# Up weights of nine single tiles copied into a ring at fixed addresses

### Which function is being tuned?

```python
h = jnp.einsum('bsd,ehd->bseh', xn, w_up)
val, gate = jnp.split(h, 2, axis=-1)
h = val * jax.nn.silu(gate)
y = jnp.einsum('bseh,edh->bsed', h, w_down)
yk = jnp.take_along_axis(y, ids[..., None], axis=2)
out = jnp.sum(yk * c[..., None], axis=2)
```

### What was edited?

The two f32 staging buffers `stage_u0` and `stage_d0`, which are no longer used when the single tiles come, get fixed places, and a ring `near` of four slots lies over them. A slot holds the up weights of one group (high and low part, two halves of the contraction, up to 512 columns) in f16. VectorE copies each group of the nine single tiles from `wall` into the ring, three or four groups ahead, after the `hid` operation and the `low` of a group, and reads the expert's number from the table once per tile. TensorE waits for the copy and takes the up weights from the ring; it no longer reads the number for the up weights of these tiles. The down weights still come from `wall`.

```diff
-        stage_u0 = sb("stage_u0", [P, KD, NUP])
-        stage_d0 = sb("stage_d0", [P, KH, D])
+        near0 = (nc.sbuf_base + 31) // 32 * 32
+        stage_u0 = nc.alloc_sbuf_tensor_at("stage_u0", [P, KD, NUP], F32, offset=near0)
+        stage_d0 = nc.alloc_sbuf_tensor_at("stage_d0", [P, KH, D], F32, offset=near0 + KD * NUP * 4)
+        near = nc.alloc_sbuf_tensor_at("near", [P, 4, 2 * KD, 4 * P], F16, offset=near0)
+        near_gap = sb("near_gap", [P, (KD * NUP + KH * D) * 4 + 32 - 4], mybir.dt.uint8)
...
+        S0 = DU + PU
+
+        def near_ap(g, lo, k, col):
+
+            return near[:, g % 4, lo * KD + k, col:col + P]
...
+            own = [0]
+
+            def bring(g):
+
+                c0 = g % 3 * 4 * P
+                n = min(NUP - c0, 4 * P)
+                if g % 3 == 0:
+                    own[0] = dve.value_load(etab[0:1, bass.ds(S0 + PU + g // 3 - NT // 2, 1)], min_val=0, max_val=R - 1)
+                src_ = wall[:, bass.ds(own[0], 1), 0:2 * KD * NUP].rearrange("p o (j n) -> p (o j) n", n=NUP)
+                v.tensor_copy(near[:, g % 4, :, 0:n], src_[:, :, c0:c0 + n]).then_inc(sem("near_ready"), 1)
...
                         if n > 0:
                             low(m_, n - 1, i - 1)
+                        if i - 1 >= S0 - 2 and 0 <= 3 * (i - 1 - S0) + n + 4 < 3 * SU:
+                            bring(3 * (i - 1 - S0) + n + 4)
...
-                if DU <= i - 1 < NU:
+                if DU <= i - 1 < S0:
                     ru = pe.value_load(etab[0:1, bass.ds(first_tile(m_) - NT, 1)], min_val=0, max_val=R - 1)
...
                         def chunk(dst, col, ru=ru):
 
+                            if i - 1 >= S0:
+                                g = 3 * (i - 1 - S0) + n
+                                c = col - n * 4 * P
+                                for k in range(KD):
+                                    ins = three(dst, near_ap(g, 0, k, c), near_ap(g, 1, k, c),
+                                                xT_h[:, m_.q, k, 0:w], xT_l[:, m_.q, k, 0:w], k == 0, k == KD - 1)
+                                return ins
...
                         wait(pe, sem("h_ready"), groups2(m_, n))
+                        if i - 1 >= S0:
+                            pe.wait_ge(sem("near_ready"), 3 * (i - 1 - S0) + n + 1)
```

### What did one profiled run look like?

One profiled execution on the slowest core, in us unless ns is written; L12 is line 12 of the kernel. 1 busy time (PEld: TensorE's weight loads), 2 busy tenths in 40 slices (PEclk: granted clock), 3 DMA queues, 4 the chain that ended last, 5 costly groups with the idle time before them and its releaser, 6 DMA issues.

```text
span 954.9 us, 27464 instructions
## 1 busy us (share of the span) xinstructions
PE 856.5 (90%) x8679; PEld 711.8 (75%) x8680; DVE 611.2 (64%) x1544; ACT 535.9 (56%) x1185; POOL 513.8 (54%) x655
## 2 busy tenths in 40 slices
PE   1688989999867889989968999999999999999985
PEld 1456667667656779869957888888888888888774
DVE  5689989989968798969955444444444444443331
ACT  1567878878736356656635555445555455554442
POOL 4257777767621088865425555555555555545332
PEclk9799999999978999989979999999999999999998
DMA  8332222225113057995533222222222222222110
GB/s 123 86 116 81 90 69 72 83 67 191 52 34 111 29 127 101 152 140 98 112 26 67 46 44 45 44 44 46 46 49 44 44 45 47 45 40 40 21 20 2
DMA packets 64129, 65.40 MB, mean 68 GB/s; under 512 B 18736, under 2 KB 59216, under 8 KB 64048
## 3 DMA queue, kind: packets, MB, share of 16 engines
q1 hardware_dynamic: 43152, 41.54, 19.1%
q0 software_dynamic: 20192, 22.05, 15.3%
q10 hardware_dynamic: 704, 0.79, 0.2%
HBM read 38.91 MB, written 26.35 MB: 68 GB/s over the span
## 4 chain that ended last, share of the span: by engine, by line
PE 55%; issue 17%; POOL 12%; DVE 6%; DMA 6%; ACT 1%; SPq 1%; POOLq 0%; DVEq 0%; ACTq 0%
PE bank L1301 18%; PE bank L1303 16%; PE bank L1302 16%; POOL rhp L531 3%; DMA xg<-rows 3%; PE bank L1457 3%; DMA stage_u<-in_wup 3%; POOL qbd L563 2%; POOL og L541 2%; POOL xs L558 2%; DVE hid L1227 1%; PE bank L1505 1%; PE bank L1504 1%; POOL b_sb L547 1%; DVE wall L940 1%
## 5 line engine op out<-in xcount | busy, mean ns | idle before, releaser
L1301 PE MATMUL bank<-xT_h,wall 128*128 128x256 f16 (+1 forms) x1232 | 330.0, 268 | 11.2 <-DVE hid L1227 10.2
L1303 PE MATMUL bank<-xT_h,wall 128*128 128x256 f16 (+1 forms) x1232 | 329.9, 268 | 0.0
L1302 PE MATMUL bank<-xT_l,wall 128*128 128x256 f16 (+1 forms) x1232 | 328.5, 267 | 0.0
L1227 DVE SCALAR_TENSOR_TENSOR hid<-bank,usc,sg 128x512 f32<-128x512 f32 (+1 forms) x120 | 82.9, 691 | 162.0 <-PE bank L1303 115.5
L1301 PEld LDWEIGHTS bank<-xT_h,wall 128*128 (+1 forms) x1232 | 121.4, 99 | 32.2 <-DVE hid L1227 11.0
L1301 PE MATMUL bank<-wall,hT_h 128*128 (+1 forms) x515 | 140.9, 274 | 0.6 <-DVE hT_h L1209 0.3
L1302 PE MATMUL bank<-wall,hT_h 128*128 (+1 forms) x515 | 140.8, 273 | 0.0
L1303 PE MATMUL bank<-wall,hT_l 128*128 (+1 forms) x515 | 140.6, 273 | 0.0
L1303 PEld LDWEIGHTS bank<-xT_h,wall 128*128 (+1 forms) x1232 | 121.3, 98 | 15.4
L1302 PEld LDWEIGHTS bank<-xT_l,wall 128*128 (+1 forms) x1232 | 121.9, 99 | 13.1
L663 POOL DMA_INDIRECT out_x<-yo,ids x71 | 112.6, 1587 | 32.9 <-issue 31.1
(11 more groups left out here) (251 smaller groups left out, 1983.3 us busy)
## 6 DMA issues: line engine op xcount, KB each, us to landing
stage_u<-in_wup SPq DMA_DIRECT2D x9, 1408.0 KB, 12.0
stage_d<-in_wdn SPq DMA_DIRECT2D x9, 512.0 KB, 10.6
xin<-in_x SPq DMA_DIRECT2D x32, 128.0 KB, 2.3
rows<-xr SPq DMA_DIRECT2D x32, 128.0 KB, 1.9
rows<-n_sb SPq DMA_DIRECT2D x32, 128.0 KB, 1.7
out_x<-b_sb SPq DMA_DIRECT2D x32, 128.0 KB, 1.8
xg<-rows SPq DMA_DIRECT2D x16, 256.0 KB, 6.7
out_x<-yo POOLq DMA_DIRECT2D x16, 256.0 KB, 8.0
```

The lines of the kernel that those rows point to most:

```text
L1227: v.scalar_tensor_tensor(hid[:, g_, 0:2 * w], vb[:, 0:2 * w], vs, sg[:, g_, 0:2 * w], ALU.mult, ALU.mult).then_inc(sem("h_ready"), 1)
L1301: m.matmul(outp, hi, whi, start=first, stop=False, skip_group_check=True)
L1302: m.matmul(outp, hi, wlo, start=False, stop=False, skip_group_check=True)
L1303: return m.matmul(outp, lo, whi, start=False, stop=last, skip_group_check=True)
```

### How long did it take before?

| what | value |
|---|---|
| time before, median of 3 | 956.37 us (956.04 to 957.35) |
| the profiled execution: its time, its span | 957.04 us, 954.9 us |
| mean granted TensorE clock, share of full | 0.964 |
| busy PE, DVE, ACT, POOL | 856.5, 611.2, 535.9, 513.8 us |

### What happened to the run time?

New time over old: 0.972, so faster.

| what | value |
|---|---|
| time after, median of 4 | 930.32 us (929.77 to 934.24) |
| time before beside it, median of 4 | 956.86 us (956.04 to 960.57) |
| ratio after to before | 0.972 (95% interval 0.9691 to 0.975), 26.5 us less |
| the profiled execution after: its time, its span | 934.24 us, 932.2 us |
| busy PE, DVE, ACT, POOL | 837.1, 626.9, 535.4, 519.2 us |

The forecast was 936 us, with a range of 931 to 943. Medians and ratios are of executions in the chip's faster state; one of the ten of the last experiment, at 969.22 us, was in the slower one and is left out.

The account below looks back on a forecast made before the run. TensorE was taken to set the pace in the nine single tiles, idle only about 0.9 us at each step's head. 956.4 - 19.8 (up matmuls) - 2.7 (table read) + 2 (waits) = 936 us, range 931 to 943.

Parts of the forecast that it names:

- the gaps: Single tiles, up matmuls: about 125 ns after every third, read as address arithmetic for two register-addressed operands.
- the head of a step: Single tiles, start of each step: 0.9 us TensorE idle; dropping one of two table reads saves 0.3, 2.7 in all.
- Fixed addresses save 2.2 us a tile in the up matmuls: Nine single tiles: 22 threes fall from 6.03 to about 3.7 us, 19.8 us in all.
- VectorE comes close to its limit: Single tiles: own work, copies and a table read make some 6 us against TensorE's period of 6.5 to 6.7.
- TensorE waits 2 us in all for copies: Nine single tiles: allowance of 2 us in all for TensorE's waits, since copies sit between hid operations.
- A copy takes about 0.7 us: VectorE, single tiles: each of three f16 copies per tile takes about 0.7 us, the three 2 us.
- the way to a slower kernel: Single tiles: copies take 6 to 7 us a tile, VectorE becomes the bound, about 966 us; slower given 0.05.
- f16 would double the rate: VectorE copies: f16 assumed to double the one-source f32 rate, itself about twice the two-source rate.

Follow-up runs that it names:

- the last experiment: Kernel before with one table read per step dropped, single tiles' down matmuls reusing the earlier register, all register addresses kept: 958.65 us, ratio 0.9953.

### Why the prediction had the gaps right and the head of a step wrong

The main cause of the gain: in the single tiles TensorE's sequencer (`PEldq` in the trace, where the address instructions and the table reads stand), and not the array, was the bound: of the 9.03 us of a tile, 56 address instructions at 124 ns and two reads at 0.65 us fill 8.2, by my estimate, while the array has work for 5.76. The change took 44 address instructions and one table read of each tile off the sequencer. With a constant up address alone, no ring and no copies, TensorE's stretch of the nine single tiles took 69.3 us instead of 93.4; the whole change brought it to 67.0, 26.4 us less, against 26.5 us in the measured medians.

- **The gap after every third matmul is address arithmetic, hidden under 256 columns but not under 128.** Right, and shown: the trace has a 46 ns instruction before each register-addressed change of weights, two for three matmuls, and with constant addresses in the same big array the gap disappears. In the kernel before at 855.06 to 856.28 us, in a unit of two tiles with the same address instructions, matmuls of 256 columns start 108 to 110 ns apart without a gap: three take 0.33 us and two address instructions 0.25. I had read the gap's cause from spacings; the instructions themselves stood in the trace.
- **Fixed addresses save 2.2 us a tile in the up matmuls, 19.8 us in all.** Close: 5.8 us fell to 3.69 and the nine tiles gave 18.9 us. The 2.2 us had been taken from the longest of the nine runs, 6.03 us.
- **Dropping one table read saves 0.3 us a tile of the 0.9 at the head, 2.7 us in all.** This is the step that failed. The heads gave back 7.5 us, all of their idle time and not a third. Two errors went into it. The first is the price of a read: it occupies the sequencer for 0.65 us, not 0.3; with one read dropped and all register addresses kept, a tile took 0.68 us less and the stretch fell by 5.45 us. The second is that I treated head and up matmuls as separate terms. They share one sequencer. With register addresses it was only 0.2 us ahead of the array when the down matmuls began, so most of the reads' time showed at the head. With fixed addresses it was 1.0 us ahead there, whether one read followed or two. Behind that point it needs 3.2 us up to the transposes with two reads (903.63 to 906.87 in the changed kernel with the second read kept), and the array has work for 2.8 us, the lead and 1.85 us of down matmuls; so 0.4 us shows. Without the second read it needs 2.6 us, the array is the bound with 3.69 up, 1.85 down and 0.22 for transposes, 5.76 us a tile, and the idle time is 0. That is also why the second read, kept in the changed kernel, cost 0.37 us a tile and not 0.65. What holds the lead at 1.0 us no run here shows.
- **VectorE comes close to its limit, and TensorE waits 2 us in all for copies.** The first half is right, the second is a smaller miss of its own: with and without ring and copies, at two reads each, the stretch differed by 0.16 us, and among TensorE's waits in the kernel after, 856 to 923 us, none is for a copy: the only one is 0.5 us for `hT_h`. The ring is filled three or four groups ahead. VectorE was busy 12.74 of 15 us in the single tiles, against 5.13 in the kernel before:

```profile
900.00:915.00 15.00, 15.00 (x220) 14.42 (x218) 12.74 (x29) 10.53 (x27) 8.16 (x12) 1.00 0.17 30
```

  This is the kernel after; the pairs are busy time and count of PE, PEld, DVE, ACT and POOL. The line of the kernel before:

```profile
900.00:915.00 15.00, 14.01 (x153) 11.11 (x153) 5.13 (x13) 6.75 (x17) 5.07 (x9) 1.00 0.13 25
```

- **A copy takes about 0.7 us; the way to a slower kernel is that copies take 6 to 7 us a tile and not 2.** Right on the size: 0.71 us for 2048 elements and 0.56 for 1536, so the slower outcome never came near. That f16 would double the rate was an assumption of mine that no row showed; 2048 elements in 0.71 us are 2.9 a ns, against 1.26 in the f32 row of 768 elements in 610 ns.

So the forecast gain was 19.8 + 2.7 - 2 = 20.5 us, and its terms measured 18.9 + 7.5 - 0 = 26.4 us. Of the 5.9 us between them the head is 4.8, the waits that did not come are 2, and the up matmuls take 0.9 off.

### What carries over to other kernels?

When matmuls are short (55 ns apart here), look at the sequencer's own instructions before the array's: count the address instructions and table reads of a period, price them from the start of one to the start of the next (124 ns and 0.65 us here, where the durations say 46 and 469 ns), and ask whether the sequencer or the array sets the period. If it is the sequencer, idle time put down to "issue" is one account with the gaps inside the stream: fixed addresses in the up matmuls took about 0.7 us off a head as well, by giving the sequencer a lead (1.0 us instead of 0.2 where the down matmuls begin, in the kernel with the constant address too). It does not work the other way round: with a read dropped alone, the gaps stayed. A copy to a fixed place on an engine with time to spare can pay for itself: here 1.98 us of VectorE a tile bought 2.90 us of TensorE (9.03 to 6.13 with both reads kept), and the dropped read 0.37 more.

### What did the runs show of the hardware?

- An address instruction lasts 46 ns in the trace, but costs more: one starts 124 ns after the other where they set the pace, as at 912.22 to 912.84 us of the kernel before, with one or two matmuls between them. The periods alone understate it, since with fixed addresses the matmuls start 55 to 60 ns apart and the array becomes the bound: 9.03 less 6.07 us is 67 ns for each of the 44 with two reads, 8.35 less 5.76 is 59 ns with one.
- A value read from a table in SBUF into a register of TensorE occupied its sequencer for 0.65 us, of which the three instructions that the trace shows make up 469 ns. It delayed the array by nothing (one read, a lead of 1.0 us), by 0.37 us a tile (a second read, the same lead) or by 0.68 us (a second read, a lead of 0.2 us).
- GpSimd's small copies took longer in the kernel in which VectorE makes its f16 copies. In the single tiles its 128x1 copy of `ids` took 762 ns in the kernel with constant addresses and no ring, and 909 ns in the changed one; `idg` went from 760 to 1167 ns:

```profile
L623 POOL COPY ids<-meta_sb 128x1 int32<-128x1 int32 x8 | 7.3, 909 | 0.0
...
L632 POOL COPY idg<-meta_sb 128x1 int32<-128x1 int32 x5 | 5.8, 1167 | 0.0
```

  The lines are of the kernel after, 880 to 920 us. With the ring, the same copies and the second read kept, `ids` took 841 ns, but `idg` only 637:

```profile
L623 POOL COPY ids<-meta_sb 128x1 int32<-128x1 int32 x7 | 5.9, 841 | 0.0
L632 POOL COPY idg<-meta_sb 128x1 int32<-128x1 int32 x5 | 3.2, 637 | 0.0
```

  No run here shows why they took longer, and the 637 ns are shorter than without any such copies. It cost nothing: at 856 to 923 us TensorE did not wait for GpSimd.
